# First attention: heads in 32-partition blocks, score products as 32-row tiles

**Profiler page.** One profiled execution on the slowest core, in us unless ns is written; L12 is line 12 of the kernel. 1 busy time (PEld: TensorE's weight loads), 2 busy tenths in 40 slices (PEclk: granted clock), 3 DMA queues, 4 the chain that ended last, 5 costly groups with the idle time before them and its releaser, 6 DMA issues. The chain is left out here.

```text
span 764.5 us, 13267 instructions
## 1 busy us (share of the span) xinstructions
PE 701.0 (92%) x4400; PEld 427.5 (56%) x4400; DVE 550.3 (72%) x1102; ACT 455.9 (60%) x957; POOL 80.1 (10%) x93
## 2 busy tenths in 40 slices
PE   3898999899999998579999999999999999999894
PEld 1454555445454544346666667665676656766573
DVE  5788888888888876447777674786757867577673
ACT  2276777777677675236667664576545666366531
POOL 4501000000100001010111110011001111010210
PEclk9999999999999999879999999999999999999997
DMA  8000000000000000000000000000000000000001
GB/s 255 0 1 0 1 1 1 1 0 0 0 0 1 1 1 1 0 2 1 1 1 2 1 1 1 2 1 0 0 0 0 0 1 1 1 1 2 2 15 42
DMA packets 8193, 6.55 MB, mean 9 GB/s; under 512 B 1232, under 2 KB 7632, under 8 KB 8016
## 3 DMA queue, kind: packets, MB, share of 16 engines
q1 hardware_dynamic: 7568, 5.85, 2.4%
q10 hardware_dynamic: 576, 0.07, 0.1%
HBM read 4.87 MB, written 1.05 MB: 8 GB/s over the span
## 5 line engine op out<-in xcount | busy, mean ns | idle before, releaser
L1373 ACT ACTIVATE probs<-ps,neg_max_b 128x128 f32<-128x128 f32 (+3 forms) x256 | 132.7, 524 | 109.8 <-DVE neg_max_b L1223 109.6
L715 DVE TENSOR_REDUCE neg_max<-ps 128x1 f32<-128x512 f32 x256 | 168.0, 687 | 40.1 <-PE ps L549 37.5
L861 ACT ACTIVATE probs<-ps 128x1024 f32<-128x1024 f32 x128 | 130.6, 1024 | 57.2 <-PE ps L568 56.1
L1223 DVE TENSOR_REDUCE neg_max_b<-ps 128x2 f32<-128x256 f32 (+3 forms) x128 | 105.2, 822 | 45.4 <-PE ps L1029 44.5
L549 PE MATMUL ps<-stack,q_stack 128*128 128x512 f32 x256 | 118.4, 470 | 16.0 <-DVE neg_max L715 9.3
L568 PE MATMUL ps<-q_stack,stack 128*128 128x512 f32 x256 | 103.3, 410 | 2.5 <-ACT q_stack L851 1.9
L549 PEld LDWEIGHTS ps<-stack,q_stack 128*128 128x128 f32 x256 | 50.2, 197 | 88.7 <-DVE neg_max L715 62.4
L1026 PE MATMUL ps<-stack 64*128 64x128 f32 (+3 forms) x768 | 93.7, 349 | 1.8 <-DVE stack L1212 1.8
L1054 PE MATMUL ps<-ident,probs 128*128 128x128 f32 x640 | 93.0, 276 | 1.7 <-ACT probs L1380 0.7
L1076 PE MATMUL ps<-probs,v_b 128*64 128x256 f32 (+3 forms) x512 | 89.9, 451 | 0.0
L1054 PEld LDWEIGHTS ps<-ident,probs 128*128 128x128 f32 x640 | 71.2, 140 | 31.4 <-ACT probs L1380 23.6
(11 more groups left out here) (132 smaller groups left out, 861.4 us busy)
## 6 DMA issues: line engine op xcount, KB each, us to landing
v_b<-in_wb SPq DMA_DIRECT2D x1, 1536.0 KB, 8.0
x_res<-in_x SPq DMA_DIRECT2D x4, 256.0 KB, 3.9
out<-x_res SPq DMA_DIRECT2D x4, 256.0 KB, 2.3
bvb<-in_bvb SPq DMA_DIRECT2D x1, 512.0 KB, 6.9
wob<-in_wob SPq DMA_DIRECT2D x1, 512.0 KB, 7.4
probs<-in_wka SPq DMA_DIRECT2D x1, 256.0 KB, 3.4
probs<-in_wqa SPq DMA_DIRECT2D x1, 256.0 KB, 3.6
ident<-in_ident ACTq DMA_DIRECT2D x1, 64.0 KB, 3.0
```

The source lines that it names most:

```text
L715: dve.tensor_reduce(c.neg_max[:, j, qt:qt + 1], ps[:, n % 2, :], AX_X, ALU.max, negate=True)\
L861: act.activation(probs(g, n // 2)[:, col:col + 2 * S].rearrange("p (k n) -> p k n", k=2), ps[:, at:at + 2, :], ACT.Exp, scale=SCALE_A).the ...
L1223: dve.tensor_reduce(c.neg_max_b[:, 2 * p:2 * p + 2, i], ps[:, at:at + 2, 0:(i + 1) * P], AX_X, ALU.max, negate=True).then_inc(c.s_max, 1)
L1373: act.activation(p_at(p, a)[:, ROW_AT[i]:ROW_AT[i] + w], ps[:, 2 * (i % 2) + a, 0:w], ACT.Exp, bias=c.neg_max_b[:, h, i:i + 1], accum_out= ...
```

**Old kernel.**

| What | Value |
|---|---|
| time, median of 3 executions (lowest, highest) | 768.0 us (766.63, 769.19) |
| span of the profiled execution | 764.5 us |
| PE busy | 701.0 us (92%), 4400 instructions |
| DVE busy | 550.3 us (72%), 1102 instructions |
| ACT busy | 455.9 us (60%), 957 instructions |
| POOL busy | 80.1 us (10%), 93 instructions |

**Reference program.**

```python
def attn_a(x, Wq, bq, Wk, bk, Wv, bv, Wo, bo):     # x: (4, 512, 128), after a layernorm
    H, hd = 16, 8
    def proj(W, b):
        return (x @ W.T + b).reshape(B, S, H, hd).transpose(0, 2, 1, 3)
    Q, K, V = (proj(Wq, bq), proj(Wk, bk), proj(Wv, bv))
    scores = jnp.einsum('bhqd,bhkd->bhqk', Q, K) * hd ** -0.5
    attn = softmax(scores)
    out = jnp.einsum('bhqk,bhkd->bhqd', attn, V)
    return out.transpose(0, 2, 1, 3).reshape(B, S, D) @ Wo.T + bo

x = x + attn_a(layernorm(x), ...)
x = x + ffn(layernorm(x), ...)
x = x + attn_b(layernorm(x), ...)                  # 16 heads of 64, causal
x = x + ffn(layernorm(x), ...)
```

**Change tried.** Only the first attention is changed. Each head now has a block of 32 partitions: 8 rows of the first part, twice 8 rows of the other parts in the order that the products need, and 8 rows of which two carry the maxima. A product of one head contracts over its 32 rows alone, so the masked copies of K and the functions that made them are gone. Score products come in segments: two heads' scores (two 32-row tiles) and then two turned scores of the other two heads, so that four consecutive products use the four row blocks. Both rings have three PSUM banks, and the exponentials take one 128x512 tile each. ScalarE leaves the projection with its bias in `pre`; GpSimd makes the low parts and the stacks from it, and the split of the maxima. The maxima come into the turned Q by a product of Q with an identity, accumulated with the turned maxima, and one ScalarE copy of 128 rows. The turned scores follow the scores by 12 segments, the loop over batches is written out, and the tail has two steps in place of three.

```diff
+STEPS = B * GROUPS
+SEGS = 8
+LAG = 4
+MAX_AT = 3 * HD_A
...
-    c.v_a = c.sb("v_a", [P, TILES, HEADS, BLK])
-    c.q_stack = c.sb("q_stack", [P, GROUPS, S], F32R)
-    c.k_group = c.sb("k_group", [P, S], F32R)
+    c.v_a = c.sb("v_a", [P, 2, TILES, HEADS, BLK])
+    c.q_stack = c.sb("q_stack", [P, 4, S], F32R)
     c.stack = c.sb("stack", [P, 8, S], F32R)
-    c.neg_max = c.sb("neg_max", [P, GROUP, TILES])
-    c.max_cols = c.sb("max_cols", [P, TILES, BLK // 2, 2])
+    c.pre = c.sb("pre", [P, 2, S])
+    c.neg_max = c.sb("neg_max", [P, 2, GROUP, TILES])
+    c.max_cols = c.sb("max_cols", [P, TILES, GROUP, BLK], F32R)
...
+    T_FIRST = SEGS + LAG
+    T_SEGS = STEPS * SEGS
...
+    def head_rows(j):
+        return slice(BLK * j, BLK * (j + 1))
+    def k_stack(n):
+        return c.stack[:, n % 4, :]
+    def k_low(n):
+        return c.stack[:, 4 + n % 2, :]
+    def q_low(n):
+        return c.stack[:, 6 + n % 2, :]
+    def q_stack(n):
+        return c.q_stack[:, n % 2, :]
+    def q_turned(n):
+        return c.q_stack[:, 2 + n % 2, :]
+    def probs(j, kt):
+        return c.probs[:, j, kt * S:(kt + 1) * S]
+    def scores_of(s, i):
+        return 2 * (i % 2), i // 2
+    def turned_of(s, i):
+        n = SEGS * s + i - T_FIRST
+        if not 0 <= n < T_SEGS:
+            return None
+        at = n % SEGS
+        return n, n // SEGS, 2 - 2 * (at % 2), at // 2
...
-            def scores(b, g, i):
-
-                j, qt = divmod(i, TILES)
-                n = 16 * g + i
-                if i == 0:
-                    pe.wait_ge(c.qa_lo, nth(b, GROUPS, g + 1))
-                if qt == 0 and j == 0:
-                    pe.wait_ge(c.km_dve, nth(b, GROUPS, g + 1))
-                elif qt == 0:
-                    pe.wait_ge(c.km_act, nth(b, HEADS - GROUPS, (GROUP - 1) * g + j))
-                pe.wait_ge(c.n_max, nth(b, MAXIMA, n - 1))
-                pe.matmul(ps[:, n % 2, :], q_stack(g)[:, qt * P:(qt + 1) * P], k_stack(g, j),
-                          start=True, stop=True).then_inc(c.n_ps, 1)
...
+            def segment(s, i):
+                if s < STEPS:
+                    j, qt = scores_of(s, i)
+                    n = 2 * (SEGS * s + i)
+                    if i == 0:
+                        pe.wait_ge(c.ka_ok, s + 1)
+                        pe.wait_ge(c.qa_ok, s + 1)
+                    if n > 1:
+                        pe.wait_ge(c.n_max, n - 1)
+                    for a in range(2):
+                        r = head_rows(j + a)
+                        pe.matmul(ps[:, (n + a) % 3, :], q_stack(s)[r, qt * P:(qt + 1) * P], k_stack(s)[r, :],
+                                  start=True, stop=True).then_inc(c.n_ps, 1)
+                turned = turned_of(s, i)
+                if turned is not None:
+                    n, g, j, kt = turned
+                    if n % SEGS == 0:
+                        pe.wait_ge(c.m_set, g + 1)
+                    if n > 0:
+                        pe.wait_ge(c.t_exp, 2 * n - 1)
+                    for a in range(2):
+                        r = head_rows(j + a)
+                        pe.matmul(ps[:, 3 + (2 * n + a) % 3, :], k_stack(g)[r, kt * P:(kt + 1) * P], q_turned(g)[r, :],
+                                  start=True, stop=True).then_inc(c.t_ps, 1)
+            def turn_maxima(g):
+                pe.matmul(ps[:, 7, :], c.ident_r[:], q_stack(g), start=True, stop=False)
                 for qt in range(TILES):
-                    mm = pe.transpose(ps[0:BLK, 7, qt * P:(qt + 1) * P],
-                                      c.max_cols[:, qt, :, :].rearrange("p a b -> p (a b)"), c.ident[:])
+                    mm = pe.matmul(ps[:, 7, qt * P:(qt + 1) * P],
+                                   c.max_cols[:, qt, :, :].rearrange("p j r -> p (j r)"), c.ident_r[:],
+                                   start=False, stop=qt == TILES - 1)
                 mm.then_inc(c.m_turned, 1)
...
+            def step(s):
+                b, g = divmod(s, GROUPS)
+                following = s + 1 < STEPS
+                outputs = g == 2 and b > 0
+                segment(s, 0)
+                if following:
+                    if s >= 3:
+                        pe.wait_ge(c.oa_tok, s - 2)
+                    project_k(s + 1)
+                segment(s, 1)
+                if s >= 2:
+                    times_values(s - 2, 1)
...
+                segment(s, 4)
+                if following:
+                    if outputs:
+                        pe.wait_ge(c.a_added, b)
+                    elif s >= 1:
+                        pe.wait_ge(c.m_set, s)
+                    else:
+                        pe.wait_ge(c.ka_pre, s + 2)
+                    project_q(s + 1)
...
+                segment(s, 7)
+                if s >= 2:
+                    if following:
+                        pe.wait_ge(c.qa_pre, s + 2)
+                    else:
+                        pe.wait_ge(c.m_set, s)
+                    turn_output(s - 2)
+                if s >= 1:
+                    if g == 0:
+                        pe.wait_ge(c.va_ok, b + 1)
+                    if g == 2 and b + 1 < B:
+                        pe.wait_ge(c.xn_lo_ok, b + 2)
+                    times_values(s - 1, 0)
...
+            def maxima(s, i):
...
+                for a in range(2):
+                    dve.wait_ge(c.n_ps, n + a + 1)
+                    dve.tensor_reduce(c.neg_max[:, s % 2, j + a, qt:qt + 1], ps[:, (n + a) % 3, :], AX_X, ALU.max,
+                                      negate=True).then_inc(c.n_max, 1)
...
+            def keep_k(n):
+                act.wait_ge(c.ka_ps, n + 1)
+                act.wait_ge(c.ka_ok, n)
+                act.activation(c.pre[:, 0, :], ps[:, 7, :], ACT.Identity,
+                               bias=c.bka[:, n % GROUPS:n % GROUPS + 1]).then_inc(c.ka_pre, 1)
+            def keep_q(n, bank=7):
+                act.wait_ge(c.qa_ps, n + 1)
+                act.wait_ge(c.qa_ok, n)
+                act.activation(c.pre[:, 1, :], ps[:, bank, :], ACT.Identity,
+                               bias=c.bqa[:, n % GROUPS:n % GROUPS + 1]).then_inc(c.qa_pre, 1)
+            def set_maxima(g):
+                act.wait_ge(c.m_turned, g + 1)
+                if g >= 2:
+                    act.wait_ge(c.t_ps, 2 * SEGS * (g - 1))
+                act.activation(q_turned(g), ps[:, 7, :], ACT.Copy).then_inc(c.m_set, 1)
...
+                for a in range(2):
+                    act.wait_ge(c.t_ps, 2 * n + a + 1)
+                    act.activation(probs(j + a, kt), ps[:, 3 + (2 * n + a) % 3, :], ACT.Exp, scale=SCALE_A)\
+                       .then_inc(c.t_exp, 1)
...
+            def split_maxima(g):
+                nm = c.neg_max[:, g % 2, :, :].rearrange("p j t -> p t j")
+                hi, lo = c.max_cols[:, :, :, MAX_AT], c.max_cols[:, :, :, MAX_AT + 1]
+                pool.wait_ge(c.n_max, 2 * SEGS * (g + 1))
+                if g > 0:
+                    pool.wait_ge(c.m_turned, g)
+                pool.tensor_copy(hi, nm).then_inc(c.m_hi, 1)
+                pool.wait_ge(c.m_hi, g + 1)
+                pool.tensor_tensor(lo, nm, hi.bitcast(F32), ALU.subtract).then_inc(c.m_lo, 1)
+            def masked(which, low):
+                return (low, c.pre[:, which, :], c.low_mask[:, which:which + 1].broadcast_to([P, S]), ALU.mult)
+            def stack_k(n):
+                pool.wait_ge(c.ka_pre, n + 1)
+                pool.tensor_tensor(*masked(0, k_low(n))).then_inc(c.ka_low, 1)
+                pool.wait_ge(c.ka_low, n + 1)
+                if n >= 4:
+                    pool.wait_ge(c.t_ps, 2 * SEGS * (n - 3))
+                pool.tensor_tensor(k_stack(n), c.pre[:, 0, :], k_low(n).bitcast(F32), ALU.subtract)\
+                    .then_inc(c.ka_ok, 1)
+            def stack_q(n):
+                pool.wait_ge(c.qa_pre, n + 1)
+                pool.tensor_tensor(*masked(1, q_low(n))).then_inc(c.qa_low, 1)
+                pool.wait_ge(c.qa_low, n + 1)
+                if n >= 2:
+                    pool.wait_ge(c.m_turned, n - 1)
+                pool.tensor_tensor(q_stack(n), c.pre[:, 1, :], q_low(n).bitcast(F32), ALU.subtract)\
+                    .then_inc(c.qa_ok, 1)
...
-        t = w.T.reshape(P, GROUPS, BLK)
-        return np.concatenate([t, t, t, np.zeros_like(t)], axis=2)
+        t = w.T.reshape(P, GROUPS, GROUP, 1, HD_A)
+        return np.concatenate([t, t, t, np.zeros_like(t)], axis=3).reshape(P, GROUPS, P)
 
     def stacked_bias(v, fill):
-        t = v.reshape(GROUPS, BLK).T
-        return np.concatenate([t, t, t, np.full_like(t, fill)], axis=0)
+        t = v.reshape(GROUPS, GROUP, 1, HD_A)
+        return np.concatenate([t, t, t, np.full_like(t, fill)], axis=2).reshape(GROUPS, P).T
...
+    low_mask = np.stack([part == 1, part == 2], axis=1)
```

(250 more changed lines are left out.)

324 lines of the change are left out of this document (84 added, 240 removed).

**Predicted.** VectorE was taken as the floor at 12.7 us a step, ScalarE close at 12.4; with incomplete overlap a step takes 14.3 us, so 16 x 2.9 is 46 us off 768: 722 us, range 702 to 748.

**After the run.** The edit cost 0.62% of the run time.

The kernel after took 772.38 us (median of 10 runs, 770.55 to 776.55), the kernel before 768.35 us in the same series (10 runs): a ratio of 1.0062, 95% interval 1.0043 to 1.0081. It is 4 us slower, where 46 us less had been forecast.

The account below looks back on a forecast made before the run.

Parts of the forecast that it names:

- Four score products on different rows would overlap: First attention, TensorE: 32-row tiles run four at a time, score products taking 2 to 4 us a step instead of 7.4.
- TensorE would leave the path: First attention: TensorE, the tight engine at 66.4 of 70 us busy, would keep about 9 us of other work a step.
- VectorE and ScalarE would set the step: First attention: VectorE becomes the floor at 12.7 us a step, with ScalarE close at 12.1 to 12.4 us.
- a serial chain through GpSimd at each step: First attention, step start: Q must pass through GpSimd before a step begins; this would cost only part of the gain.
- A step of 14.3 us: First attention: expected length of each of the 16 steps, against 17.2 us before, so 46 us gained.
- extras: First attention: VectorE and ScalarE work not fully overlapping, as TensorE serves both three-bank rings in fixed order; step 14.3 us.
- the step before was put at 17.2 us: First attention of the kernel before: 65 maxima in 70 us, sixteen a step, gave 17.2 us, the stage about 275 us.
- The clock as the way to the slower side: First attention: a less busy TensorE may lose its clock, stage 13 us longer, kernel 781 us; chance of slower 0.08.
- Start and tail as even: Around the sixteen steps: two steps of tail for three, against a longer start on GpSimd, no net change.

**Why the prediction was wrong.**

The forecast was 722 us (702 to 748), faster with a chance of 0.89; measured were 772.4 us against 768.4.

**What took the gain.** The main cause is the place of one small operation of VectorE, the 0.54 us division of an earlier step's output, behind two row maxima of 0.69 us each. The first attention runs in 16 steps of four heads. In twelve of them TensorE needs the PSUM bank that this division reads for the next projection of K, and as its order is fixed too, it stood idle 1.9 us (23.2 us in all) with the next scores behind that wait. Moving the division ahead of the two maxima, and nothing else, brought 772.4 to 736.6 us. Moving also the addition of the batch's output ahead of two maxima and a normalisation, for which TensorE waited 3.0, 3.0 and 2.0 us in three of the steps, brought 727.2 us, which is 41 us faster than the kernel before and inside the range that was forecast.

**Four score products on different rows would overlap, TensorE would leave the path, and VectorE and ScalarE would set the step: the overlap held, the rest did not.** Row tiles do overlap: four products of 32 rows and 512 columns took 0.51 us together, where full ones follow each other every 0.23 us. Eight such groups a step are 4.1 us by that, the upper end of the 2 to 4 us that were forecast. The Trainium skill, page "TensorEngine Tiling (Array Packing)", section "Theoretical Speedup", states a speedup of up to four times where the small dimension, here the contraction, is at most 32; by that, as an estimate, four tiles would stream in the time of one full product, and the trace does not contradict it, as a single full product's span with its latency is already 0.39 to 0.50 us. But TensorE's queue, with its waits, went on setting the pace: VectorE sat idle ahead of its maxima for 20.1 of 70 us, 10.5 before. With the row tiling taken back (which leaves the separation of the four heads out, the scores being sums over four heads) the kernel after was only 4 us slower (776.4), as part of the added work went into waits (the two of the division and the addition fell from 31.2 to 20.8 us in all) and the clock fell once in place of ten times; with both operations moved the same edit cost 26.5 us (753.7 against 727.2). The other 14 us between 753.7 and the 768.2 before come with the rest of the change (no mask copies, work moved to GpSimd, other rings, another order), which no run took apart. The forecast's other fear, a serial chain through GpSimd at each step, does not show: among the waits of TensorE between the first score product and the last maximum the trace names none that GpSimd ended.

**A step of 14.3 us: this is the step that failed.** It was made from sums of busy time, 12.7 us for VectorE and 12.1 to 12.4 for ScalarE, plus 1.6 us for "extras" that do not overlap. The single durations were right (maxima 0.686 us for 0.687, exponentials 0.604 for 0.594), and the sum for VectorE was on the high side: it was busy 183.8 us in the stage, 11.5 a step. The term that failed is the 1.6 us for what does not overlap: the steps took 265.0 us, 16.6 each, so 5.1 us a step lie above VectorE's busy time. It had been set without following the waits of TensorE's new order: each wait on VectorE for a bank should have been priced as what stands ahead of the releasing operation in VectorE's queue together with that operation, 1.29 + 0.54 us for the division and 1.29 + 1.11 + 0.68 for the addition. The kernel's program shows both places. With both moved the steps of a batch took 11.9, 12.9, 12.0 and 16.8 us, 13.4 on average. VectorE was busy 11.9 us of that (47.5 of the 53.6 us of a batch), so without the two waits the allowance is about what is left over, 1.5 us. That 727.2 us is close to the forecast 722 is in part luck: the sixteen steps took 13.6 us each, 0.7 less than forecast, and start and tail together 8.6 us more than before, where nothing had been forecast. A second fault is smaller: the step before was put at 17.2 us from one stretch of 70 us, 275 us for the stage, while the sixteen took 267.1 us, 16.7 each, so a step of 14.3 us would have brought 38 us and not 46.

**The clock as the way to the slower side: named, and wrong in its reach.** The forecast doubled TensorE's 9 us of other work a step for a lasting low clock, without the score products themselves, and came to 781 us. TensorE was at 1.2 GHz up to 56 us and then in ten dips of 3.4 to 6.8 us, nine of them within one of the two waits or just behind it. The first step of the third batch ran at the full clock both with the wait and without it, in 14.9 and 12.9 us, so a wait costs 2.0 us by itself; other steps, with a dip, went from 15.3 or 15.4 to 11.9 or 12.0, 3.4 us, of which I put 1.4 down to the dip. The Trainium skill, page "TensorE: Matmul & The Clock Gate", section "What's actually happening", says that the slow state is the default and activity releases it; the trace agrees, in that the dips went when the waits went (1.00 from 52 to 239 us). Holding the clock up by force did not help: with TensorE's idle time filled by products of constants it was granted 1.00 from 60 us to the end of the stage, and the kernel took 783.4 us, as that work is not free either.

**Start and tail as even: wrong by 9.6 us.** The start cost 2.2 us. The tail from the last maximum to the second attention took 57.6 us in place of 50.2, with the clock at half from 285.0 to 298.6 us. Behind the last maximum there are 24 exponentials of one tile, at 0.604 us 14.5 us by my estimate; before there were 10 of two tiles, at 1.024 us 10.2 us. The last of them ended 30.8 us behind the last maximum, and 16.6 before. The tail was hardly shorter with both operations moved (56.6 us). No run changed the tail, so what the exponentials and the clock cost there is argued and not shown.

**What to carry to other kernels.**

When a change relieves the busiest engine, the order of the small operations can become the bottleneck: list each wait of the in-order engine and price it by all that stands ahead of the releasing operation in the other engine's queue, not by that operation alone. An operation that frees a shared buffer belongs ahead of long work that nobody waits for yet. If all engines show less busy time and the span is no shorter, look for two engines that wait for each other before doubting the optimised instruction.

**What was unexpected of the hardware.**

A step with a 1.9 us wait took up to 3.4 us longer than the same step without it, as in most of them the clock of TensorE fell as well: granted 0.90 of full between 110 and 180 us with the waits, and 1.00 without them. The lighter kernel also reached the full clock later: with 32-row tiles at 56 us, with the same products over all 128 rows at 28 us, and its first three steps took 49.4 us against 40.9. With the two operations moved the order was the same, 52 us against 37. GpSimd working 29 of 70 us did not slow VectorE: its maxima from PSUM took 686 ns, and 687 ns before.
